# Moving three small pieces of VectorE's and ScalarE's order where attention ends and the experts begin

**Trace summary.** One profiled execution on the slowest core, in us unless ns is written; L12 is line 12 of the kernel. 1 busy time (PEld: TensorE's weight loads), 2 busy tenths in 40 slices (PEclk: granted clock), 3 DMA queues, 4 the chain that ended last, 5 costly groups with the idle time before them and its releaser, 6 DMA issues.

```text
span 143.6 us, 2502 instructions
## 1 busy us (share of the span) xinstructions
PE 135.1 (94%) x900; PEld 125.2 (87%) x900; DVE 118.4 (82%) x184; ACT 104.5 (73%) x188; POOL 4.3 (3%) x15
## 2 busy tenths in 40 slices
PE   7999899999999999999999999999999999999760
PEld 2775576769999999999999999999999999999650
DVE  2855984889999999989999999999999999622260
ACT  3209869869999888898987788988997688222340
POOL 2001400003000000000000000000000000000000
PEclk9999999999999999999999999999999999999999
DMA  3999999997768999999898899999998940266187
GB/s 98 403 430 360 344 432 435 411 401 317 275 231 345 333 314 355 392 325 377 320 377 339 256 378 360 363 393 376 385 352 303 332 184 0 102 236 248 40 295 253
DMA packets 9595, 44.76 MB, mean 312 GB/s; under 512 B 864, under 2 KB 4976, under 8 KB 6256
## 3 DMA queue, kind: packets, MB, share of 16 engines
q1 hardware_dynamic: 9440, 44.58, 82.5%
q10 hardware_dynamic: 144, 0.02, 0.1%
HBM read 40.41 MB, written 4.19 MB: 311 GB/s over the span
## 4 chain that ended last, share of the span: by engine, by line
PE 82%; DMA 8%; ACT 2%; SPq 2%; issue 1%; DVE 1%; DVEq 0%; ACTq 0%
PE ps_gu L904 40%; PE ps_acc L936 12%; PE ps_x L936 10%; DMA raw<-wqkvT 8%; PE ps_t L915 3%; PE ps_gu L950 3%; PE ps_gu L873 3%; PE ps_gu L806 3%; PE ps_t L950 2%; ACT slot_hi L394 1%; PE ps_gu L830 1%; PE ps_acc L830 1%; PE ps_t L751 1%; PE ps_gu L751 1%; PE ps_t L842 1%
## 5 line engine op out<-in xcount | busy, mean ns | idle before, releaser
L372 ACT ACTIVATE slot_hi<-raw 128x704 fp32r<-128x704 f32 x64 | 46.9, 789 | 0.0
L904 PE MATMUL ps_gu<-slot_hi,x1T_hi 128*128 128x352 f32 x120 | 39.8, 332 | 0.0
L904 PE MATMUL ps_gu<-slot_hi,x1T_lo 128*128 128x352 f32 x120 | 38.8, 323 | 0.0
L904 PE MATMUL ps_gu<-slot_lo,x1T_hi 128*128 128x352 f32 x120 | 38.8, 323 | 0.0
L533 DVE TENSOR_TENSOR slot_lo<-raw,slot_hi 128x1408 fp32r<-128x1408 f32 x24 | 38.1, 1618 | 0.5 <-ACT slot_hi L372 0.4
L525 DVE TENSOR_TENSOR slot_lo<-raw,slot_hi 128x816 fp32r<-128x816 f32 (+3 forms) x32 | 26.0, 880 | 0.0
L374 ACT ACTIVATE slot_hi<-raw 128x816 fp32r<-128x816 f32 (+3 forms) x32 | 22.8, 782 | 1.8 <-PE ps_acc L936 1.0
L904 PEld LDWEIGHTS ps_gu<-slot_hi,x1T_hi 128*128 128x128 f32 x120 | 22.6, 188 | 0.1
L904 PEld LDWEIGHTS ps_gu<-slot_lo,x1T_hi 128*128 128x128 f32 x120 | 22.6, 188 | 0.0
L904 PEld LDWEIGHTS ps_gu<-slot_hi,x1T_lo 128*128 128x128 f32 x120 | 22.5, 188 | 0.0
L521 DVE TENSOR_TENSOR slot_lo<-raw,slot_hi 128x704 fp32r<-128x704 f32 x16 | 13.7, 884 | 0.2 <-ACT slot_hi L372 0.2
(11 more groups left out here) (184 smaller groups left out, 216.7 us busy)
## 6 DMA issues: line engine op xcount, KB each, us to landing
raw<-gate_up SPq DMA_DIRECT2D x15, 1408.0 KB, 8.3
raw<-down_left SPq DMA_DIRECT2D x4, 1496.0 KB, 8.4
raw<-down_right SPq DMA_DIRECT2D x4, 1320.0 KB, 8.0
raw<-wqkvT SPq DMA_DIRECT2D x3, 1024.0 KB, 9.6
out<-raw SPq DMA_DIRECT2D x4, 544.0 KB, 3.3
raw<-gate_up SPq DMA_DIRECT2D x2, 704.0 KB, 12.2
raw<-projT SPq DMA_DIRECT2D x2, 512.0 KB, 4.7
wo<-woT SPq DMA_DIRECT2D x1, 1024.0 KB, 15.1
```

Of the source, the lines that this page charges most:

```text
L372: act.activation(gate_part(slot_hi, u)[:, k, :, 0:HALF], gate_raw(u, k), ACT.Copy).then_inc(hi_done, 1)
L904: ins = pe.matmul(ps_gu[:, 2 * (u % 2) + g, 0:HALF], x[:, c], w[:, c, g, 0:HALF], start=(c == 0 and n == 0), stop=(c == DC - 1 and n == 2))
```

**Timings so far.**

| what | before |
|---|---|
| median of 3 runs | 144.95 us (144.42 to 145.13) |
| the profiled execution | 145.1 us |
| its span | 143.6 us |
| TensorE products, busy | 135.1 us (94%) |
| TensorE weight loads, busy | 125.2 us (87%) |
| VectorE, busy | 118.4 us (82%) |
| ScalarE, busy | 104.5 us (73%) |
| GpSimd, busy | 4.3 us (3%) |
| share of TensorE in the chain that ended last | 82% |
| granted clock of TensorE | 1.0 of full speed |

**Computes.**

```python
h = rms_norm(proj(rms_norm(emb_table[ids])))
h = h + attention(layernorm(h))                  # x2 is the layernorm's input, centred
x = layernorm(h)
routing = softmax(x @ gate_w.T + gate_b) + expert_bias
comb = the two largest of routing, 0 elsewhere
for e in range(8):
    g, u = split(x @ w_gate_up[e].T, 2)          # 2 x 704 columns
    out += (silu(g) * u) @ w_down[e].T * comb[:, e]
h = h + out
```

**Modification.** On ScalarE, the copy of the turned LATER half of x2 to its high part stands in front of the square of that half instead of behind it. On VectorE, unit 1's low part of chunk 0 stands behind x2's LATER half and the two small operations on the mean, instead of in front of them; unit 1's low part of chunk 1 stands behind the low part of x2's LATER half instead of in front of it. Nothing is added or left out.

```diff
             square_half(FIRST, 1)
+            turned_hi_half(x2T_hi, LATER, x2_turned, 2, x2T_hi_ready)
             square_half(LATER, 2)
-            turned_hi_half(x2T_hi, LATER, x2_turned, 2, x2T_hi_ready)
             split_hi(1, 2)
             split_hi(1, 3)
             split_hi(2, 0)
...
             turned_lo_half(x2T_lo, x2T_hi, FIRST, x2T_hi_ready, 1, x2T_lo_ready)
-            split_lo(1, 0)
             attended_half(LATER, 2)
             dve.tensor_scalar(minus_rinv, rinv, -1.0, None, ALU.mult).then_inc(softmax_step, 1)
             dve.wait_ge(softmax_step, 3)
             dve.scalar_tensor_tensor(out=h2_mean, in0=attn_sum, scalar=minus_rinv, in1=hb_mean, op0=ALU.mult,
                                      op1=ALU.add).then_inc(h2_meaned, 1)
+            split_lo(1, 0)
+            turned_lo_half(x2T_lo, x2T_hi, LATER, x2T_hi_ready, 2, x2T_lo_ready)
             split_lo(1, 1)
-            turned_lo_half(x2T_lo, x2T_hi, LATER, x2T_hi_ready, 2, x2T_lo_ready)
             split_lo(1, 2)
```

**Estimate beforehand.** It took TensorE's chain of waits and products from 32 us on to set the end. 144.95 us plus 0.3 us of late gated product gave 145.25 us; it predicted 145.2 us, range 144.7 to 145.8.

**Effect.** New time over old: 1.0079, so slower.

The changed kernel takes 145.94 us (median of 18 runs, 145.3 to 147.01) against 144.85 us (144.16 to 145.65) of the kernel before: ratio 1.0079, 95% interval 1.0063 to 1.0096, so 1.1 us slower. The range of the prediction ended at 145.8 us.

A forecast was written before the change was run, and what follows sets the result against it.

The forecast's parts named there:

- The high part of x2's second half cannot come earlier, so the change gains nothing at that place: ScalarE and VectorE near 32 us: x2's second half waits for TensorE either way; gain 0.05 us at most.
- The square moves behind the high part and delays ScalarE's next high parts by 0.49 us: ScalarE: second square and accumulator read, 0.49 us, run later; unit 1's third high part starts at 33.26, not 32.77.
- The logits, the choice of experts and the first gated product move by about 0.5 us in one chain behind VectorE's third low part of unit 1, and TensorE is reached 0.3 us late: VectorE to TensorE: first gated product ends near 39.0 instead of 38.46; its turning's weight load comes about 0.3 us late.
- The part of that delay that is VectorE's: VectorE: third low part waits for ScalarE's high part, with the second now ahead too; 33.58 becomes about 34.1.
- TensorE has no slack behind the turning and carries the delay to the end: TensorE from the weight load at 38.69, 0.23 us behind the gated product's end: about 0.3 us late, carried through.
- Unit 1's and 2's parts stay ahead of their products: TensorE's products of units 1 and 2: their parts still come before they are wanted; no time added.

**Why the prediction was wrong.**

The main cause of the loss: the change put two of VectorE's low parts (each subtracts 128x704 rounded weights from the raw ones, both inputs in SBUF) back to back (33.01 to 34.69) over the moment at which GpSimd adds the two sums of squares (start 33.05). GpSimd did not get through until they had ended: 1.73 us instead of 0.65. The factor k2, by which the router's logits are scaled, came at 35.45, VectorE waited 0.83 us for it with the router's logits, the first gated product ended at 39.60, and TensorE's weight load for it waited 1.24 us with almost nothing behind it to take that up: the stretch from TensorE's first expert product to the turning of that gated product grew by 1.12 us. With the second input of just these two low parts taken from PSUM, in the same order (a kernel for its time alone, as they then hold other numbers), the sum took 0.30 us, TensorE's wait fell to 0.29 us and the kernel from 1.0079 to 1.0025 of the time before.

The Trainium skill bears on this in "SBUF — State Buffer", section "Who interferes with whom": a VectorE instruction with two SBUF inputs contends with a GpSimd instruction that reads SBUF, over a read port the two engines share, and one with at most one SBUF input, outside the two-port performance modes, does not. The traces agree on both: the sum took 1.73 us under the two low parts with both inputs in SBUF, and 0.30 us under the same two with one of them in PSUM.

Point by point, each step of the prediction in a few words:

- **The high part of x2's second half cannot come earlier, so the change gains nothing at that place: right.** ScalarE waits 0.88 us for TensorE's turning, and VectorE took x2's second half at the same point of TensorE's work (0.54 us ahead of the turning, as before), after idling 1.00 us for the attention product. What both engines wait for there is TensorE, and the change did not make it earlier.
- **The square moves behind the high part and delays ScalarE's next high parts by 0.49 us: right in kind, and harmless by itself.** In the trace they came 0.40 us later, measured from the high part. With ScalarE's part of the change alone the kernel took 144.82 us against 144.83.
- **The logits, the choice of experts and the first gated product move by about 0.5 us in one chain behind VectorE's third low part of unit 1, and TensorE is reached 0.3 us late: this step failed.** It counted only what stands in VectorE's own queue. The logits have a second input, k2, from GpSimd, and the prediction did not look at it. With the second input of the two low parts in PSUM, so that GpSimd was not held up, the stretch from the first expert product to the turning was 8.91 us, 0.17 us over before; in the changed kernel it was 9.86 us. So by the traces 0.95 of the 1.12 us that the stretch lost are GpSimd's (by the times about 0.8 of 1.1 us: 0.0079 - 0.0025 of 144.83 us), and the prediction had 0 for them.
- **The part of that delay that is VectorE's: right as a wait, too large as a cost.** With VectorE's part of the change alone TensorE waited 0.31 us for the gated product, but the stretch grew by 0.19 us and the median by 0.07 us. As the square stood in its old place there, VectorE's order alone makes this wait. In the changed kernel, too, VectorE runs the two low parts without a gap, so the third did not wait for ScalarE's high part, where the prediction had it wait.
- **TensorE has no slack behind the turning and carries the delay to the end: right but for 0.12 us.** The weight load waited 1.24 us and the stretch grew by 1.12 us (0.31 and 0.19 us with VectorE's part alone); the median grew by 145.94 - 144.85 = 1.09 us.
- **Unit 1's and 2's parts stay ahead of their products: right.** TensorE shows no wait inside unit 1, and behind the turning its products run as before.

Why neither part alone did it: the sum starts when the second square is done. With VectorE's part alone that was earlier, at 31.94, under one low part only, and the sum took 0.65 us as before. With ScalarE's part alone the sum started at 32.97, but VectorE was idle up to 33.59, waiting for a high part, and the sum took 0.30 us. Only both together laid the sum under two low parts without a gap. By their medians ScalarE's and VectorE's parts alone cost -0.01 us and 0.07 us against 144.83 us (by their intervals at most 0.3 and 0.2 us); together they cost 1.1 us.

The clock is no part of it: the granted clock was 0.995 of full speed in the changed kernel and also 0.995 in the profiled executions of the two kernels with one part alone, which lost nothing that the times show.

**What to carry to other kernels.**

Before reordering one engine's queue, list what every other engine does in the same microsecond, GpSimd too, even if it is busy 3% of the time and works on one element: here it sat between ScalarE's square and VectorE's logits. As the runs here have it, a short GpSimd instruction on a path that matters wants a VectorE that is idle, or busy with instructions with at most one SBUF input; letting VectorE wait 0.96 us on purpose cost no more than letting it run. And two reorderings that are free alone are to be timed together, since the collision belongs to the pair.

**What the runs showed of the hardware.**

- A GpSimd sum of one element in each partition took 0.30 us when VectorE was idle or had one SBUF input (three traces), 0.65 us under one VectorE low part of 0.88 us (two traces), and 1.73 us under two without a gap. It was not let in at the seam between the two.
- The power behind it, with two tensor inputs, was let in at such a seam: in the run with VectorE's part alone it started at 32.67 with a pair of low parts at 32.66, and took 1.31 us, 0.73 us over its undisturbed 0.58, so that it ended at 33.98, 0.36 us ahead of the pair. Why the sum, which also takes a column as its scalar, missed the seam and the power didn't was not tried. The Trainium skill, "SBUF — State Buffer", section "SBUF: two separate sides", has the side that started first keep the shared ports for the whole instruction; the traces agree for the first low part, which started first and held the sum up. The sum also lost to the second, which started about 0.8 us after the sum's row (an estimate: a low part of 0.88 us that ends at 34.69); if the row's start is the start that is meant, they differ there, and the measurement decides. In the other order no hold shows: in the kernel before a low part that began at 33.58, 0.25 us after the power had begun (33.33, 0.58 us), took 0.89 us, where the one at 32.19 took 0.88.
- A row of this kind stood in the trace of the kernel before. An earlier power, of two elements in each partition, took 1.75 us, beginning 0.06 us behind two VectorE instructions with both inputs in SBUF, and ended at 15.80, ahead of their end at 16.35. No run took it without them, so how much of its time is theirs is not shown.

```profile
14.05 1.75 POOL L352 TENSOR_TENSOR stat<-stat,exponent 128x2 f32<-128x2 f32 x1 [3.23 <-DVE stat L628]
```

```profile
13.99 2.36 DVE L591 TENSOR_TENSOR interT_lo<-raw,interT_hi 128x1024 fp32r<-128x1024 f32 x2
```

- GpSimd's rows were steady enough here to be read: 0.30 us three times and 0.57 or 0.58 us for the undisturbed power in five traces. The Trainium skill, "Perfetto Trace Analysis", section "GPSIMD Engine Instruction", calls such spans unreliable and advises start-to-start spacing; by that the sum took 34.87 - 33.05 = 1.82 us in the changed kernel and 34.46 - 34.07 = 0.39 us with the PSUM input, the same picture.
